# When the rope tables are asked for, smaller first pieces with TensorE run on zeros ahead of them, and the last down product in two halves

## The edit

Block 0 comes in nine pieces: two of one chunk, then seven of two. Wk and Wv lie in DRAM as one row per partition, so that any run of chunks can be cut from them. VectorE first fills 512 columns of a buffer with zeros, and TensorE multiplies them twelve times into a PSUM bank that the value product later starts afresh. SyncE asks for the rope tables when the last x piece of block 0 is in, where it was the fourth of eight. The last down product of the last group is computed as two of 256 columns, each with its own scaling, addition and statistics; the last token block's mean is taken from five sets of statistics. VectorE also waits for the masks ahead of attention.

```diff
+X0_PIECES = [(0, 1), (1, 2)] + [(_i, _i + 2) for _i in range(2, 16, 2)]
...
-    wk_d = nc.dram_tensor("wk", [8, 128, 1024], F32, kind="ExternalInput").ap()
-    wv_d = nc.dram_tensor("wv", [8, 128, 1024], F32, kind="ExternalInput").ap()
+    wk_d = nc.dram_tensor("wk", [128, ND * 512], F32, kind="ExternalInput").ap()
+    wv_d = nc.dram_tensor("wv", [128, ND * 512], F32, kind="ExternalInput").ap()
...
         def pe_kv(t):
-            for pc in range(8):
-                dcs = range(2 * pc, 2 * pc + 2)
+            t.wait_ge(s_warm, 1)
+            for i in range(12):
+                t.matmul(Bk[7][:], ExpT[:, 0:128], ExpT[:, 0:512], start=True, stop=True)
+            for pc, piece in enumerate(X0_PIECES):
+                dcs = range(*piece)
                 t.wait_ge(s_wk[pc], 16)
                 t.wait_ge(s_x0[pc], 16)
...
         def dve_kv(v):
+            v.memset(ExpT[:, 0:512], 0.0).then_inc(s_warm, 1)
...
         def dve_attn(v):
+            v.wait_ge(s_const, 32)
...
+        def down_unit(g, i):
+            if g == NG - 1 and i >= 31:
+                return NT - 1, D - 512 + (i - 31) * 256, D - 256 + (i - 31) * 256
+            return i // 4, i % 4 * 512, i % 4 * 512 + 512
...
-                        mm = t.matmul(Bk[4 + k % 4][:], At[s][:, tt * 128:(tt + 1) * 128],
-                                      Wd[s][:, fq * 512:(fq + 1) * 512], start=(s == 0), stop=(s == GRP - 1))
+                        mm = t.matmul(Bk[4 + k % 4][:, 0:hi - lo], At[s][:, tt * 128:(tt + 1) * 128],
+                                      Wd[s][:, lo:hi], start=(s == 0), stop=(s == GRP - 1))
...
-                for i in range(32):
-                    tt, fq, k = i // 4, i % 4, 32 * g + i
-                    xs = X32[:, tt * D + fq * 512: tt * D + (fq + 1) * 512]
+                for i in range(33 if last else 32):
+                    tt, lo, hi = down_unit(g, i)
+                    k, w = 32 * g + i, hi - lo
+                    xs = X32[:, tt * D + lo: tt * D + hi]
...
-                        dve_stats(v, 1, tt, fq)
-                        if fq == 3:
-                            dve_mean(v, 1, tt, 32 + i + 1)
+                        v.bn_stats(Stat[:, i * 6:(i + 1) * 6], xs).then_inc(s_bn, 1)
+                        if hi == D:
+                            dve_mean(v, 1, tt, 32 + i + 1, 5 if tt == NT - 1 else 4)
...
         @block.gpsimd
         def _(g):
-            for pc in range(8):
-                g.dma_start(Wk[:, pc * 1024:(pc + 1) * 1024], wk_d[pc]).then_inc(s_wk[pc], 16)
...
+            for pc, (lo, hi) in enumerate(X0_PIECES):
+                cs = slice(lo * 512, hi * 512)
+                g.dma_start(Wk[:, cs], wk_d[:, cs]).then_inc(s_wk[pc], 16)
...
         @block.sync
         def _(sy):
-            sy.wait_ge(s_x0[3], 16)
+            sy.wait_ge(s_x0[-1], 16)
             for dst, src in ((Ck, ck_d), (Sk, sk_d)):
                 sy.dma_start(dst[:], src).then_inc(s_tab, 16)
```

More of the change, by code:

```diff
@@ L100, in build_program @@
         Msk = at("Msk", 640, 256, BF16)
[L101 to L106, removed]
+        Stat = at("Stat", 1152, (NT * 4 + 1) * 6, F32)
+        Mv = at("Mv", 1952, NT * 2, F32)
+        Sd1 = at("Sd1", 2016, NT, F32)
+        Rstd = at("Rstd", 2048, NT, F32)
+        Nb = at("Nb", 2080, NT, F32)
+        R16 = at("R16", 2112, 16, F32)
         Gs = [at(f"Gs{i}", 3072 + i * 1024, 512, BF16) for i in range(2)]
@@ L159, in build_program @@
         s_tab, s_scal, s_const, s_sd = (sem(n) for n in ("tab", "scal", "const", "sd"))
-        s_wk = [sem(f"wk{i}") for i in range(8)]
-        s_wv = [sem(f"wv{i}") for i in range(8)]
-        s_x0 = [sem(f"x0{i}") for i in range(8)]
+        s_wk = [sem(f"wk{i}") for i in range(len(X0_PIECES))]
+        s_wv = [sem(f"wv{i}") for i in range(len(X0_PIECES))]
+        s_x0 = [sem(f"x0{i}") for i in range(len(X0_PIECES))]
+        s_warm = sem("warm")
         s_x = [sem(f"x{i}") for i in range(4, 16)]
@@ L210, in pe_kv @@
                     mm = pe_k(t, 0, j, dcs)
-                    if pc == 7:
+                    if piece[1] == 16:
                         mm.then_inc(s_k, 1)
@@ L489, in dve_xb, with dve_stats, dve_mean @@
                           Pt[WBANK[tt]][:].rearrange("p (d t) -> p d t", t=128)).then_inc(s_xbv, 1)
-        def dve_stats(v, n, tt, fq):
-            k = 32 * n + 4 * tt + fq
+        def dve_stats(v, tt, fq):
             v.bn_stats(Stat[:, (4 * tt + fq) * 6:(4 * tt + fq + 1) * 6],
                        X32[:, tt * D + fq * 512: tt * D + (fq + 1) * 512]).then_inc(s_bn, 1)
-        def dve_mean(v, n, tt, count):
+        def dve_mean(v, n, tt, count, parts):
             v.wait_ge(s_bn, count)
             v.bn_aggr(Mv[:, 2 * tt:2 * tt + 2],
-                      Stat[:, 24 * tt:24 * tt + 24]).then_inc(s_ag, 1)
+                      Stat[:, 24 * tt:24 * tt + 6 * parts]).then_inc(s_ag, 1)
         def dve_rstd(v, n, tt):
@@ L524, in dve_wo @@
                 v.wait_ge(s_res, k + 1)
-                dve_stats(v, 0, tt, fq)
+                dve_stats(v, tt, fq)
                 if fq < 3:
                     continue
-                dve_mean(v, 0, tt, k + 1)
+                dve_mean(v, 0, tt, k + 1, 4)
                 if tt >= 2:
@@ L568, in pe_ffn @@
                 g = c // GRP
-                for i in range(32):
-                    tt, fq, k = i // 4, i % 4, 32 * g + i
+                for i in range(33 if g == NG - 1 else 32):
+                    tt, lo, hi = down_unit(g, i)
+                    k = 32 * g + i
                     if k >= 4:
@@ L636, in dve_ffn @@
                         v.wait_ge(s_ev, k - 1)
-                    v.tensor_tensor(Tmp[k % 2][:], Bk[4 + k % 4][:], SdB[:, fq * 512:(fq + 1) * 512],
+                    v.tensor_tensor(Tmp[k % 2][:, 0:w], Bk[4 + k % 4][:, 0:w], SdB[:, lo:hi],
                                     ALU.mult).then_inc(s_tm, 1)
                     v.wait_ge(s_tm, k + 1)
-                    v.tensor_tensor(xs, xs, Tmp[k % 2][:], ALU.add).then_inc(s_ev, 1)
+                    v.tensor_tensor(xs, xs, Tmp[k % 2][:, 0:w], ALU.add).then_inc(s_ev, 1)
                     if last:
                         v.wait_ge(s_ev, k + 1)
-                        dve_stats(v, 1, tt, fq)
-                        if fq == 3:
-                            dve_mean(v, 1, tt, 32 + i + 1)
-                        if fq == 0 and tt >= 1:
+                        v.bn_stats(Stat[:, i * 6:(i + 1) * 6], xs).then_inc(s_bn, 1)
+                        if hi == D:
+                            dve_mean(v, 1, tt, 32 + i + 1, 5 if tt == NT - 1 else 4)
+                        if lo == 0 and tt >= 1:
                             dve_rstd(v, 1, tt - 1)
@@ L678, in _ @@
         def _(g):
-            for pc in range(8):
-                g.dma_start(Wk[:, pc * 1024:(pc + 1) * 1024], wk_d[pc]).then_inc(s_wk[pc], 16)
[L681 to L684, removed]
+            for pc, (lo, hi) in enumerate(X0_PIECES):
+                cs = slice(lo * 512, hi * 512)
+                g.dma_start(Wk[:, cs], wk_d[:, cs]).then_inc(s_wk[pc], 16)
+                g.dma_start(Xf3[:, lo:hi, 0:512],
+                            x_d[0, :, cs].rearrange("p (d t) -> p d t", t=512)).then_inc(s_x0[pc], 16)
+                g.dma_start(Wv[:, cs], wv_d[:, cs]).then_inc(s_wv[pc], 16)
             for nb in range(1, 4):
@@ L786 @@
             Wq[:, perm].reshape(16, 128, 16, 128).transpose(2, 1, 0, 3).reshape(16, 128, 2048)),
-        "wk": np.ascontiguousarray(Wk.reshape(8, 2, 128, 512).transpose(0, 2, 1, 3).reshape(8, 128, 1024)),
-        "wv": np.ascontiguousarray(Wv.reshape(8, 2, 128, 512).transpose(0, 2, 1, 3).reshape(8, 128, 1024)),
+        "wk": np.ascontiguousarray(Wk.reshape(16, 128, 512).transpose(1, 0, 2).reshape(128, ND * 512)),
+        "wv": np.ascontiguousarray(Wv.reshape(16, 128, 512).transpose(1, 0, 2).reshape(128, ND * 512)),
         "wo": np.ascontiguousarray(
```

## The program it belongs to

```python
# x: [4, 2048, 2048]; 32 query heads, 8 key/value heads of 64
q = rope(x @ Wq); k = rope(x @ Wk); v = x @ Wv      # k, v repeated 4 times
att = softmax(causal(q @ k.T / 8)) @ v
x = layernorm(x + att @ Wo)
gate = silu(x @ ((wq_gate - 128) * s_gate[:, None]).T)       # [.., 5632]
up   =      x @ ((wq_up   - 128) * s_up[:, None]).T
down = (gate * up) @ ((wq_down - 128) * s_down[:, None]).T   # [.., 2048]
x = layernorm(x + down)
```

## The kernel as it stood

| what | value |
|---|---|
| median of 3 runs | 1555.48 us (1555.3 to 1555.54) |
| the profiled execution, its time | 1554.81 us |
| its span, slowest core (all cores) | 1553.2 us (1550.9 to 1553.2) |
| granted TensorE clock, by core | 0.993 to 0.994 |
| TensorE busy | 1515.9 us (98%) |
| VectorE busy | 722.0 us (46%) |
| ScalarE busy | 413.1 us (27%) |
| DMA moved | 119.98 MB, mean 77 GB/s |

### One profiled run, no edit

The page is one execution under the profiler, slowest core; times in us unless marked ns, Lnnn a source line. Parts: engine busy times, 40 slices in busy tenths (PEclk is TensorE's granted clock), DMA queues, the critical chain, the costliest instruction groups (busy, mean ns, idle before and its releaser), DMA issues.

```text
span 1553.2 us, 20911 instructions; the slowest of 8 cores (1550.9 to 1553.2 us)
## 1 busy us (share of the span) xinstructions
PE 1515.9 (98%) x7424; PEld 647.6 (42%) x7424; DVE 722.0 (46%) x1262; ACT 413.1 (27%) x468; POOL 107.9 (7%) x194
## 2 busy tenths in 40 slices
PE   5899999999999999999999999999999999999997
PEld 2344333333333445544444444444444444444443
DVE  0344676677676435532155222255222255222287
ACT  0102878877887203410100001100001000010022
POOL 6000000000000000011100110100111000011000
PEclk9999999999999999999999999999999999999999
DMA  9960101111103991287710567700767700777223
GB/s 169 161 93 14 28 16 28 28 23 20 28 1 55 234 192 62 34 136 113 113 27 1 92 112 122 115 8 1 110 113 114 112 1 8 115 122 109 41 84 133
DMA packets 39267, 119.98 MB, mean 77 GB/s; under 512 B 3712, under 2 KB 12032, under 8 KB 37376
## 3 DMA queue, kind: packets, MB, share of 16 engines
q0 software_dynamic: 32992, 98.68, 40.2%
q1 hardware_dynamic: 6176, 19.97, 3.7%
HBM read 208.91 MB, written 8.39 MB: 140 GB/s over the span
## 4 chain that ended last, share of the span: by engine, by line
PE 88%; DVE 4%; DMA 3%; ACT 3%; issue 2%; POOL 1%; DVEq 0%; ACTq 0%; POOLq 0%
PE Bk L544 39%; PE Bk L578 15%; PE Po L323 8%; PE Pq L199 7%; PE Bk L440 7%; PE Ps L306 5%; PE Bk L190 3%; PE Bk L183 3%; DMA Xf<-x 3%; ACT ExpT L367 2%; DVE X L640 1%; DVE Tmp L637 1%; DVE Stat L493 1%; PE Pt L434 0%; PE Bk L199 0%
## 5 line engine op out<-in xcount | busy, mean ns | idle before, releaser
L544 PE MATMUL Bk<-Xb,Wg 128*128 128x512 bf16 x1408 | 318.3, 379 | 0.0
L544 PE MATMUL Bk<-Xb,Wu 128*128 128x512 bf16 x1408 | 318.3, 379 | 0.0
L367 ACT ACTIVATE ExpT<-Ps 128x1024 bf16<-128x1024 f32 (+1 forms) x320 | 295.1, 938 | 73.7 <-PE Ps L306 70.9
L578 PE MATMUL Bk<-Wd,At 128*128 128x512 bf16 x1408 | 304.5, 379 | 0.0
L608 DVE SCALAR_TENSOR_TENSOR At<-Bk,Su,Gs 128x512 bf16<-128x512 f32 x88 | 66.1, 751 | 441.7 <-PE Bk L544 438.7
L588 ACT ACTIVATE Gs<-Bk,Sg 128x512 bf16<-128x512 f32 x88 | 60.5, 687 | 763.3 <-PE Bk L544 763.3
L578 PEld LDWEIGHTS Bk<-Wd,At 128*128 128x128 bf16 x1408 | 137.7, 98 | 166.2
L544 PEld LDWEIGHTS Bk<-Xb,Wu 128*128 128x128 bf16 x1408 | 137.7, 98 | 165.9
L544 PEld LDWEIGHTS Bk<-Xb,Wg 128*128 128x128 bf16 x1408 | 137.7, 98 | 165.6
L323 PE MATMUL Po<-ExpT,Vst 128*128 128x512 bf16 (+3 forms) x768 | 165.4, 332 | 2.6 <-DVE AoT L402 1.9
L637 DVE TENSOR_TENSOR Tmp<-Bk,SdB 128x512 f32<-128x512 f32 x128 | 88.2, 689 | 89.6 <-PE Bk L578 89.4
(11 more groups left out here) (64 smaller groups left out, 730.5 us busy)
## 6 DMA issues: line engine op xcount, KB each, us to landing
Wg<-wg POOLq DMA_DIRECT2D x44, 512.0 KB, 10.4
Wu<-wu POOLq DMA_DIRECT2D x44, 512.0 KB, 12.5
Wd<-wd POOLq DMA_DIRECT2D x44, 512.0 KB, 6.9
Wq<-wq POOLq DMA_DIRECT2D x16, 512.0 KB, 6.3
Wo<-wo POOLq DMA_DIRECT2D x4, 2048.0 KB, 25.1
X<-xt SPq DMA_DIRECT2D x4, 2048.0 KB, 42.8
out<-X SPq DMA_DIRECT2D x7, 1024.0 KB, 3.9
Xf<-x POOLq DMA_DIRECT2D x12, 512.0 KB, 54.5
```

The source lines that it names most:

```text
L367: a.activation(ExpT[:, (n % R) * 1024:(n % R + 1) * 1024].rearrange("p (e c) -> p e c", c=512)[:, :, 0:w2], Ps[n % 2][:].rearrange("p (e c ...
L544: mm = t.matmul(out[:], w[:, dc * 128:(dc + 1) * 128], Xb[:, dc * NO + th * 512: dc * NO + (th + 1) * 512], start=(dc == 0), stop=(dc == 15))
L578: mm = t.matmul(Bk[4 + k % 4][:], At[s][:, tt * 128:(tt + 1) * 128], Wd[s][:, fq * 512:(fq + 1) * 512], start=(s == 0), stop=(s == GRP - 1))
```

## Forecast, written ahead of the run

The prediction took DMA to bound the first stage and VectorE the end. It summed 1555.5 - 0.5 (head) + 0.5 (tail), with a little for a clock drop that may go, to 1555.2 us, range 1553.2 to 1556.7.

## Measured

Run time stayed within half a per cent, up by 0.4%.

The change makes the kernel slower. The median is 1561.72 us (1560.76 to 1562.4, 6 runs) against 1555.51 us; the ratio is 1.004 with a 95% interval of 1.0029 to 1.005, so 4.5 to 7.8 us. Some executions fell in a slower state of the chip, in which the cores of one die are granted a lower clock; every ratio compares executions outside it.

What follows compares the result with a forecast made beforehand.

Steps and rivals of the forecast that it cites:

- The bytes ahead of the second block's fourth piece stay the same, so it still lands near 56.5 + 3 x 3.35 = 66.6 us.: First stage, tables moved behind block 0: the second block's fourth x piece lands near 66.6 us, at 3.35 us per piece.
- TensorE is through at 70.0 instead of 70.5 us.: First stage: after 3.45 us of work on the second block's fourth piece, TensorE finishes earlier; head -0.5 us.
- the way to the other side: Second block starved by tables: half clock adds 3.4 us to the fourth piece's 16 matmuls; 1558.9 us; slower chance 0.04.
- Zeros and smaller first pieces: 0.: First stage, block 0: zeros and smaller pieces give speed only where TensorE then waits anyway, so 0 us.
- Tail: +0.5 us.: Kernel's end: halves add three operations of about 0.42 us to full VectorE; its chain grows from 2.4 to 2.9 us.

## Looking back

### Why the prediction was wrong

The prediction was 1555.2 us, between 1553.2 and 1556.7; the kernel took 1561.72 us, 6.2 us more than before. The main cause of the loss is the new placement of Wk and Wv in DRAM. Each became one row of 32 KB per partition, where a piece had been one block of 512 KB. That alone, in the kernel before, cost 5.1 us (ratio 1.0033, interval 1.0021 to 1.0045) of the 6.2. It is the distance of 32 KB that costs most of it: the same rows 36 KB apart cost 1.2 us, with an interval (0.9997 to 1.0019) that holds zero.

**A step that was missing.** The prediction had no term for the placement: it was put at nothing, without a reason. It counted bytes, and took it that a piece lands when its bytes have had their turn. The bytes nearly did: with the rows alone the DMA moved 9.88 MB in the first 60 us against 10.08, a shortfall of 1.2 us at 165 GB/s. But TensorE waits for the last of a transfer's sixteen parts. With the rows alone, first and last part of block 0's last Wv transfer landed 12.0 us apart, where it had been 5.1. The last part of that transfer came at 57.3 us instead of 52.9, that of the first x piece of block 1 (the second block of 512 tokens) at 60.6 instead of 56.0 (medians of the eight cores). The key product of block 1 started at 74.0 to 75.1 us instead of 69.6 to 70.5. Parts of the x transfers behind, of untouched placement, were late as well, which fits their place behind Wk and Wv on the same queue.

**"The bytes ahead of the second block's fourth piece stay the same, so it still lands near 56.5 + 3 x 3.35 = 66.6 us."** Right for the tables. With only the request for the rope tables moved behind block 0, this piece's last part landed 66.6 us after the start (median of the eight cores), against 65.2 before. Wrong for the whole change: with the rows alone it was 70.0 us.

**"TensorE is through at 70.0 instead of 70.5 us."** Wrong even for the tables alone. Two steps failed. The last wait was taken to be the one for block 1's fourth piece; it was the one for its second, which the 2 MB of tables held up. And all matmuls were priced at full clock. With the tables late alone, block 0 finished 6 us sooner (some 8 were forecast), but TensorE then stood still for 6.28 us, until the second piece was in at 60.18 us, and came back at 1.2 GHz (granted clock 0.50): 48 matmuls took 12.74 us, where 48 at full clock are 10.36. The key product started at 72.92 us, and the kernel took 2.2 us more (ratio 1.0014, 1.0003 to 1.0025). The prediction had named a half clock as the way to the other side, for the 16 matmuls of the fourth piece, and gave it 3.4 us. It came at the second piece and measured 2.4. It should have been the likeliest case and not the rare one (slower by over 0.2% had a chance of 0.04): the trace before already had the same fall behind a wait of 5.73 us, and moving the tables only moved that wait to where more matmuls follow without another one. The Trainium skill, in "TensorE: Matmul & The Clock Gate", tells of this clock falling after idle time in its section on HAM oscillation; the trace before agrees, with 3.57 us for the eight matmuls behind its wait of 5.73 us and 1.89 us for eight later on.

**Zeros and smaller first pieces: 0.** It held as far as it was tried. The pieces alone measured 1.0004 (0.9995 to 1.0013). The zeros were not run alone. With them, real matmuls started at full clock at 6.31 us (four in 1.03 us), but TensorE then waited 0.93 and 1.95 us for the next transfers, and by 14.97 us the clock had fallen again (eight matmuls in 3.57 us): what is done sooner is waited for again.

**"Tail: +0.5 us."** Right. A half-width operation of VectorE took 0.41 to 0.43 us (estimated 0.42), and the chain from the last product's first operation to the mean grew from 2.37 to 2.95 us. With the halves alone the time measured 1.0001 (0.9991 to 1.0011), which can't tell 0.6 us from none.

**The parts do not add.** Rows 5.1 and tables 2.2 with halves 0.6 would be 7.9 us; together they measured 6.2. In the whole change TensorE waited for block 1's second piece until 64.35 us and then ran its last 48 matmuls in 11.7 us. Taken out of the whole change, the rows gave back 2.5 us (ratio 1.0024 instead of 1.004) and the late request for the tables 0.6 us (1.0036), which is within the intervals. Each alone already makes TensorE wait on the same transfers; that this is why the parts do not add was not tried separately.

What is shown is that the distance sets the drift. Why 32 KB does is not. The Trainium skill, "DMA: Bandwidth & Descriptors", section "Latency and other measured facts", has row pitches at large powers of two: plain copies keep about 207 GB/s at 512 KiB, fall at 2 MiB and above, and an added 4 KiB restores them; it calls the reason, partitions that alias onto the same memory channels, an inference. Here the same remedy helps (5.1 us to 1.2), but the pitch is far smaller, the transfers convert as they go, and the total rate hardly falls (165 GB/s over the first 60 us with the rows alone, 168 before); the parts drift apart. The x blocks lay at the same 32 KB in the kernel before and there the spread stayed at 5 us, so x alone at that distance does not do it. Whether Wk and Wv would do it without x beside them, whether moving x off 32 KB as well would gain anything, and how other distances behave was not tried.

### What to carry to other kernels

A new slice of a DRAM tensor is a change of its placement, and has to be costed as one: look at the distance between the partitions' rows, and try it padded before judging anything else; here 4 KB more per row turned a loss of 5.1 us into one of 1.2. Where a stage is bound by DMA, moving a transfer moves a wait; price it by where TensorE then idles and how many matmuls follow the idle time at half clock, not by bytes alone. Splitting the last unit of work did not pay here, because VectorE was still busy with the unit before when it came.

### What the runs showed of the hardware that was not expected

- Two weight tensors whose partitions lie 32 KB apart in DRAM, beside x, which lay so already, spread the sixteen parts of one 256 KB transfer over 11 to 12 us by the end of a 6 MB stream, at nearly the same total rate (165 GB/s over the first 60 us, 168 before); 36 KB apart, 5 us.
- The drift stays for transfers behind it on the same queue: the fourth x piece of block 1 still had 14.4 us between its first and last part with the rows alone, and 19.8 us when the tables came in between. The spread that the tables alone make, 12.0 us in one piece, is gone in the next (5.6 us).
- Waits of 6.28 and 6.31 us cost the next 48 matmuls 2.4 and 2.5 us of clock; the waits of 0.5 to 2 us in block 0 mostly none.
